# A decoder layer on one core: later batches' rows loaded behind the first batch's fills, those fills on two queues, four products at the head of TensorE's queue, new instruction orders

**Profiler page.** How to read it: one execution, slowest core, us unless ns; L and a number is a source line. 1 busy time by engine, 2 the same in 40 slices (tenths; PEclk the granted TensorE clock), 3 DMA queues, 4 the chain that set the end, 5 groups by cost and what they waited for, 6 DMA issues and landing times.

```text
span 329.8 us, 7921 instructions
## 1 busy us (share of the span) xinstructions
PE 257.2 (78%) x3121; PEld 147.7 (45%) x3121; DVE 217.0 (66%) x550; ACT 166.6 (51%) x246; POOL 133.2 (40%) x229
## 2 busy tenths in 40 slices
PE   2939799998999999999989968769857148999000
...
GB/s 174 230 204 235 126 128 67 74 132 121 2 42 125 168 60 10 139 202 86 58 38 121 130 123 135 95 45 55 1 33 34 13 8 129 18 41 40 43 245 127
DMA packets 32020, 31.79 MB, mean 96 GB/s; under 512 B 8537, under 2 KB 26506, under 8 KB 31728
## 3 DMA queue, kind: packets, MB, share of 16 engines
...
...
## 4 chain that ended last, share of the span: by engine, by line
PE 58%; DVE 12%; issue 8%; DMA 7%; POOL 5%; ACT 4%; SPq 3%; POOLq 0%; ACTq 0%; DVEq 0%
PE p_d L481 27%; PE p_out L481 17%; PE p_m L481 10%; POOL slots_d L1140 3%; SPq L387 3%; DMA w_qkv<-in_w_qkv_t 2%; ACT probs L752 2%; DVE negmax L958 1%; DMA slots_d<-pay,slot 1%; PE p_m L622 1%; DVE pay L1016 1%; DVE fin_stats L1046 1%; DMA stack<-parts_k 1%; DMA probs_x<-y_d 1%; PE p_m L630 1%
## 5 line engine op out<-in xcount | busy, mean ns | idle before, releaser
L752 ACT ACTIVATE probs<-p_d 128x1024 f32<-128x1024 f32 x80 | 80.3, 1026 | 27.1 <-PE p_d L481 26.8
L481 PE MATMUL p_d<-stack 64*128 64x384 bf16 (+3 forms) x512 | 67.5, 306 | 11.0 <-DVE negmax L958 3.4
L481 PE MATMUL p_d<-c_bf 64*128 64x128 bf16 (+2 forms) x1057 | 66.8, 215 | 11.5 <-DMA slots_d<-pay,slot 11.5
L481 PEld LDWEIGHTS p_d<-c_bf 64*128 64x128 bf16 (+1 forms) x1057 | 50.3, 97 | 30.8 <-issue 17.2
L958 DVE TENSOR_REDUCE negmax<-p_d 128x2 f32<-128x1024 f32 x32 | 38.8, 1223 | 13.2 <-PE p_d L481 12.7
L1140 POOL DMA_INDIRECT slots_d<-pay,slot x32 | 31.7, 991 | 38.0 <-DVE slot L926 19.5
L481 PE MATMUL p_out<-probs,v_s 128*32 128x256 f32 (+3 forms) x512 | 44.4, 442 | 0.0
L481 PEld LDWEIGHTS p_d<-stack 64*128 64x128 bf16 x512 | 25.3, 95 | 41.2 <-issue 12.1
L763 ACT ACTIVATE probs_x<-p_d 77x1024 f32<-77x1024 f32 x32 | 31.5, 1022 | 8.4 <-PE p_d L481 8.1
L960 DVE TENSOR_REDUCE negmax<-p_d 128x2 f32<-128x768 f32 x32 | 30.5, 954 | 5.9 <-PE p_d L481 5.5
L804 ACT ACTIVATE probs<-p_d,b 128x256 f32<-128x256 f32 x32 | 13.2, 471 | 36.7 <-PE p_d L481 36.7
...
## 6 DMA issues: line engine op xcount, KB each, us to landing
...
```

Source lines behind the costliest of these rows:

```text
L481: return nc.tensor.matmul(dst, lhs, rhs, start=start, stop=stop)
L752: nc.scalar.activation(probs["s"][:, g % 2, u, :], two_banks(("E", b, g, u))[:].rearrange("p e n -> p (e n)"), ACT.Exp, scale=SCALE).then_ ...
```

**Starting point.**

| | kernel before |
|---|---|
| median of three runs | 336.56 us (332.16 to 340.95) |
| the profiled execution's own time | 331.73 us |
| its span in the profile | 329.8 us |
| mean granted TensorE clock, as a share of full speed | 0.927 |
| TensorE busy | 257.2 us (78%) |
| VectorE busy | 217.0 us (66%) |
| ScalarE busy | 166.6 us (51%) |
| GpSimd busy | 133.2 us (40%) |
| chain of waits: TensorE, VectorE, "issue", DMA | 58%, 12%, 8%, 7% |

**Computes.**

```python
qkv = x @ W_qkv.T
q, k, v = jnp.split(qkv, 3, axis=-1)
...
scores = jnp.einsum('bhqd,bhkd->bhqk', q, k) * scale
scores = scores - slopes * rel
scores = jnp.where(causal_mask, jnp.finfo(scores.dtype).min, scores)
weights = jax.nn.softmax(scores, axis=-1)
out = jnp.einsum('bhqk,bhkd->bhqd', weights, v)
...
x = _layernorm(x + _L0_attn_ref(x, L0_attn_W_qkv, L0_attn_W_o), axis=-1)
x = _layernorm(x + _L0_xattn_ref(x, ctx_1024, ctx_1024, ...), axis=-1)
x = _layernorm(x + _L0_ffn_ref(x, L0_ffn_Wg, L0_ffn_W1, L0_ffn_b1, L0_ffn_W2, L0_ffn_b2), axis=-1)
```

**Modification.** Four things are changed. The loads of x_t for batches 1 to 3 no longer stand at the head of SyncE's queue but are events (LX) of its list, the first of which waits until all fills of batch 0 have landed. Four of the twelve fills of batch 0 (fq:0:2, fk:0:1, fk:0:2) are issued by ScalarE instead of SyncE. TensorE begins with four bf16 products of 512 columns on a buffer that VectorE has filled with ones; they go to p_out and nobody reads them. All five lists are new: in TensorE's, the U of batch 0 come directly behind q, k and v of batch 0 and use the buffers 0, 1 and 2 in turn, and the projections of batches 1 to 3 stand between the U and E events of batch 0. Only the beginnings of the lists are shown.

```diff
 ORDER_PE = """
-q:0@M k:0@0 v:0@1 q:1@M k:1@0 v:1@M q:2@0 k:2@M q:3@1 U:0:0:0@2 U:0:0:1@2 U:0:0:2@2 U:0:0:3@2 U:0:0:4@0 U:0:1:0@2 xk:0@M U:0:1:1@0 vx:0@M
-U:0:1:2@2 U:0:1:3@0 M:0:0@M k:3@M U:0:1:4@2 U:0:2:0@0 E:0:0:0@2 U:0:2:1@0 E:0:0:1@2 U:0:2:2@1 E:0:0:2@0 U:0:2:3@2 PV:0:0:0@O E:0:0:3@0
...
+q:0@M k:0@0 v:0@1 U:0:0:0@0 U:0:0:1@1 U:0:0:2@2 U:0:0:3@0 U:0:0:4@1 q:1@M U:0:1:0@2 k:1@M U:0:1:1@0 U:0:1:2@1 v:1@M U:0:1:3@2 M:0:0@M
+U:0:1:4@0 q:2@M U:0:2:0@1 U:0:2:1@2 k:2@M E:0:0:0@0 E:0:0:1@1 vx:0@M U:0:2:2@0 E:0:0:2@2 U:0:2:3@1 M:0:1@M PV:0:0:0@O E:0:0:3@0 U:0:2:4@2
...
 ORDER_ACT = """
-qh:0 kh:0 qm:0 vc:0 km:0 qc:1 kc:1 vc:1 qc:2 kc:2 xkc:0 Mc:0:0 e:0:0:0 qc:3 e:0:0:1 kc:3 e:0:0:2 e:0:0:3 Mc:0:1 e:0:0:4 Mc:0:2 e:0:1:0
...
+qh:0 kh:0 qm:0 vc:0 km:0 fq:0:2 fk:0:1 fk:0:2 qc:1 kc:1 vc:1 Mc:0:0 qc:2 kc:2 e:0:0:0 e:0:0:1 e:0:0:2 Mc:0:1 e:0:0:3 xkc:0 e:0:0:4 e:0:1:0
...
 ORDER_DVE = """
-qr:0 kr:0 ql:0 kl:0 m:0:0:0 m:0:0:1 m:0:0:2 m:0:0:3 m:0:0:4 m:0:1:0 m:0:1:1 vxb:0 m:0:1:2 m:0:1:3 m:0:1:4 m:0:2:0 m:0:2:1 m:0:2:2 m:0:2:3
...
+qr:0 kr:0 ql:0 kl:0 m:0:0:0 m:0:0:1 m:0:0:2 m:0:0:3 m:0:0:4 m:0:1:0 m:0:1:1 m:0:1:2 m:0:1:3 m:0:1:4 m:0:2:0 m:0:2:1 vxb:0 m:0:2:2 m:0:2:3
...
 ORDER_POOL = """
-q1:1 k1:1 q2:1 k2:1 q3:1 k3:1 q4:1 k4:1 s:0:0 xk1:0 xk2:0 xk3:0 q1:2 k1:2 q2:2 k2:2 q3:2 k3:2 q4:2 k4:2 s:0:1 xk4:0 s:0:2 s:0:3 s:1:0 s:1:1
...
+q1:1 q2:1 k1:1 s:0:0 q3:1 k2:1 q4:1 k3:1 k4:1 s:0:1 xk1:0 s:0:2 xk2:0 xk3:0 xk4:0 q1:2 k1:2 q2:2 k2:2 s:0:3 q3:2 k3:2 q4:2 k4:2 s:1:0 s:1:1
...
 ORDER_SP = """
-fq:0:0 fk:0:0 fk:0:1 fq:0:2 fk:0:2 fq:0:1 consts rows fq:1:0 fk:1:0 fq:1:1 fk:1:1 fq:1:2 fk:1:2 tok:0 later d:0:0 fxk:0:1 xrows fxk:0:0
...
+fq:0:0 fq:0:1 fk:0:0 LX:1 tok:0 later consts LX:2 rows fq:1:0 d:0:0 xrows LX:3 fq:1:2 fk:1:1 fq:1:1 fk:1:2 d:0:1 fk:1:0 fxk:0:0 clear:0
...
@@ -266,7 +266,7 @@
         stack_in = [sem(f"stack_in{i}") for i in range(2)]
         xq_in = [sem(f"xq_in{i}") for i in range(2)]
         xk_in = sem("xk_in")
-        tok_in = sem("tok_in")
+        tok_in, warmed = sem("tok_in"), sem("warmed")
         nm_step = {k: sem(f"nm_step_{k}") for k in "sx"}
         max_in = {"s": [sem(f"max_in{g}") for g in range(NG)], "x": [sem(f"max_in_x{h}") for h in range(2)]}
         norm_step = sem("norm_step")
@@ -358,6 +358,22 @@
         def rows(t, i):
             return t[i * S:(i + 1) * S, :].rearrange("(p t) d -> p t d", p=P)
 
+        def fill(engine, name, b, c):
+
+            kind, w = name[1], "qk".index(name[1])
+            home = stack[b % 2]
+            if name == "fq" and c == 0:
+
+                if b >= 2:
+                    wait_full(engine, ("E", b - 2, NG - 1, 4))
+                    engine.dma_start(home[TOP::8, 0], a["c_zero"]).then_inc(stack_in[b % 2], 16)
+            engine.wait_ge(part_out[kind], parted(kind, b, c))
+            if b >= 2:
+                wait_full(engine, ("E", b - 2, NG - 1, 4))
+            for n in range(PRODUCTS):
+                if (Q_PARTS, K_PARTS)[w][n] == c:
+                    engine.dma_start(home[n::8, w], parts[kind][:, c]).then_inc(stack_in[b % 2], 16)
+
         NORMED = [what for what in SEQUENCE["DVE"] if what[0] == "n"]
 
         @block.sync
@@ -365,26 +381,16 @@
             sp.dma_start(x_t[:, 0:S], a["x_t"][:, 0:S]).then_inc(xt_in[0], 16)
             sp.dma_start(stack[0][TOP::8], a["c_top"]).then_inc(stack_in[0], 16)
             sp.dma_start(stack[0][ALIBI::8], a["c_alibi"]).then_inc(stack_in[0], 16)
-            for b in range(1, B):
-                sp.dma_start(x_t[:, b * S:(b + 1) * S], a["x_t"][:, b * S:(b + 1) * S]).then_inc(xt_in[b], 16)
 
             for what in SEQUENCE["SP"]:
                 name, b = what[0], what[1] if len(what) > 1 else 0
                 if name in ("fq", "fk"):
-                    kind, w = name[1], "qk".index(name[1])
-                    c = what[2]
-                    home = stack[b % 2]
-                    if name == "fq" and c == 0:
-
-                        if b >= 2:
-                            wait_full(sp, ("E", b - 2, NG - 1, 4))
-                            sp.dma_start(home[TOP::8, 0], a["c_zero"]).then_inc(stack_in[b % 2], 16)
-                    sp.wait_ge(part_out[kind], parted(kind, b, c))
-                    if b >= 2:
-                        wait_full(sp, ("E", b - 2, NG - 1, 4))
-                    for n in range(PRODUCTS):
-                        if (Q_PARTS, K_PARTS)[w][n] == c:
-                            sp.dma_start(home[n::8, w], parts[kind][:, c]).then_inc(stack_in[b % 2], 16)
+                    fill(sp, name, b, what[2])
+                if name == "LX":
+
+                    if b == 1:
+                        sp.wait_ge(stack_in[0], stack_total(0))
+                    sp.dma_start(x_t[:, b * S:(b + 1) * S], a["x_t"][:, b * S:(b + 1) * S]).then_inc(xt_in[b], 16)
                 if name == "rows":
 
                     sp.dma_start(stack[1][TOP::8], a["c_top"]).then_inc(stack_in[1], 16)
@@ -499,6 +505,12 @@
                 for _ in range(count):
                     mm(bank, identb, c_bf[:, 0:4, :].rearrange("p k n -> p (k n)"))
 
+
+            pe.wait_ge(warmed, 1)
+            plain = u_sb[:, 0, :].bitcast(BF16)
+            for _ in range(4):
+                mm(p_out[:], plain[:, 0:P], plain[:, 0:S])
+
             for what in SEQUENCE["PE"]:
                 name, b = what[0], what[1]
                 if what in IDLE:
@@ -709,6 +721,9 @@
 
             for what in SEQUENCE["ACT"]:
                 name, b = what[0], what[1]
+                if name in ("fq", "fk"):
+
+                    fill(act, name, b, what[2])
                 if name in ("qh", "kh", "qm", "km"):
 
                     kind, c = name[0], "hm".index(name[1])
@@ -819,6 +834,7 @@
         @block.vector
         def _(dve):
             V = nc.vector
+            V.memset(u_sb[:, 0, :], 1.0).then_inc(warmed, 1)
 
             def spread(kind, b):
```

More of the change, by code:

```diff
@@ L43 @@
 ORDER_PE = """
-q:0@M k:0@0 v:0@1 q:1@M k:1@0 v:1@M q:2@0 k:2@M q:3@1 U:0:0:0@2 U:0:0:1@2 U:0:0:2@2 U:0:0:3@2 U:0:0:4@0 U:0:1:0@2 xk:0@M U:0:1:1@0 vx:0@M
-U:0:1:2@2 U:0:1:3@0 M:0:0@M k:3@M U:0:1:4@2 U:0:2:0@0 E:0:0:0@2 U:0:2:1@0 E:0:0:1@2 U:0:2:2@1 E:0:0:2@0 U:0:2:3@2 PV:0:0:0@O E:0:0:3@0
-U:0:2:4@1 M:0:1@M E:0:0:4@2 U:0:3:0@0 PV:0:0:1 U:0:3:1@1 PV:0:0:2 U:0:3:2@0 M:0:2@M U:0:3:3@2 E:0:1:0@1 v:2@M E:0:1:1@0 U:0:3:4@1 E:0:1:2@2
-U:1:0:0@0 PV:0:1:0 E:0:1:3@1 U:1:0:1@2 E:0:1:4@0 U:1:0:2@1 PV:0:1:1 E:0:2:0@0 U:1:0:3@2 E:0:2:1@1 PV:0:1:2 U:1:0:4@0 E:0:2:2@2 U:1:1:0@1
@@ L48 @@
[L48 to L67, removed]
@@ L68 @@
-XU:3:1:1@1 XU:3:1:2@2 XM:3:0@M XE:3:0:0@0*13 X2:2@M XM:3:1@1 XE:3:0:1@2 XE:3:0:2@0 L:2@M XE:3:0:3@1 XV:3:0:0@O*7 XE:3:1:0@0 XV:3:0:1 XE:3:1:1@1
-XE:3:1:2@0 C:2@M XE:3:1:3@2 T:3:x:0@0 XV:3:1:0@O*2 XV:3:1:1 T:3:x:1@M*3 O:3:x@M P:3:x@M X2:3@M*10 L:3@M C:3@M*17
+q:0@M k:0@0 v:0@1 U:0:0:0@0 U:0:0:1@1 U:0:0:2@2 U:0:0:3@0 U:0:0:4@1 q:1@M U:0:1:0@2 k:1@M U:0:1:1@0 U:0:1:2@1 v:1@M U:0:1:3@2 M:0:0@M
+U:0:1:4@0 q:2@M U:0:2:0@1 U:0:2:1@2 k:2@M E:0:0:0@0 E:0:0:1@1 vx:0@M U:0:2:2@0 E:0:0:2@2 U:0:2:3@1 M:0:1@M PV:0:0:0@O E:0:0:3@0 U:0:2:4@2
@@ new lines @@
+xk:0@M U:0:3:0@1 E:0:0:4@0 PV:0:0:1 U:0:3:1@2 E:0:1:0@0 M:0:2@M U:0:3:2@1 PV:0:0:2 E:0:1:1@2 U:0:3:3@0 q:3@M E:0:1:2@1 U:0:3:4@2 E:0:1:3@0
+PV:0:1:0 E:0:1:4@1 U:1:0:0@2 E:0:2:0@0 PV:0:1:1 U:1:0:1@1 E:0:2:1@2 U:1:0:2@0 PV:0:1:2 U:1:0:3@1 E:0:2:2@2 PV:0:2:0@O M:0:3@M U:1:0:4@0
+E:0:2:3@2 U:1:1:0@1 k:3@M E:0:2:4@0 U:1:1:1@2 PV:0:2:1 U:1:1:2@0 M:1:0@M U:1:1:3@1 E:0:3:0@2 PV:0:2:2 E:0:3:1@0 T:0:s:0@M E:0:3:2@2
+U:1:1:4@1 E:0:3:3@0 PV:0:3:0 U:1:2:0@2 E:0:3:4@1 U:1:2:1@0 PV:0:3:1 M:1:1@M U:1:2:2@1 E:1:0:0@2 U:1:2:3@0 v:2@M E:1:0:1@1 U:1:2:4@2 PV:0:3:2
@@ new lines @@
+E:1:0:2@0 U:1:3:0@1 PV:1:0:0@O U:1:3:1@0 E:1:0:3@1 U:1:3:2@2 T:0:s:1@M U:1:3:3@0 E:1:0:4@1 PV:1:0:1 E:1:1:0@2 U:1:3:4@1 PV:1:0:2 M:1:2@M
+E:1:1:1@0 U:2:0:0@2 O:0:s@M U:2:0:1@1 E:1:1:2@0 P:0:s@M E:1:1:3@2 PV:1:1:0 U:2:0:2@0 E:1:1:4@1 U:2:0:3@2 PV:1:1:1 E:1:2:0@0 U:2:0:4@1
+M:1:3@M PV:1:1:2 U:2:1:0@2 E:1:2:1@0 v:3@M E:1:2:2@1 U:2:1:1@0 E:1:2:3@2 PV:1:2:0@O E:1:2:4@1 U:2:1:2@0 E:1:3:0@2 PV:1:2:1 U:2:1:3@1 M:2:0@0
+E:1:3:1@2 PV:1:2:2 E:1:3:2@0 U:2:1:4@1 E:1:3:3@2 PV:1:3:0 U:2:2:0@0 E:1:3:4@1 U:2:2:1@2 PV:1:3:1 U:2:2:2@0 PV:1:3:2 X1:0@1 U:2:2:3@2 M:2:1@M
@@ new lines @@
+U:2:2:4@0 E:2:0:0@1 xq:0@M E:2:0:1@2 U:2:3:0@1 E:2:0:2@0 T:1:s:0@M E:2:0:3@2 U:2:3:1@1 PV:2:0:0@O U:2:3:2@0 E:2:0:4@1 U:2:3:3@2 T:1:s:1@M
+PV:2:0:1 E:2:1:0@0 U:2:3:4@1 E:2:1:1@2 M:2:2@M PV:2:0:2 E:2:1:2@0 U:3:0:0@1 E:2:1:3@2 PV:2:1:0 M:2:3@M XU:0:0:0@0 E:2:1:4@1 O:1:s@M
+E:2:2:0@2 XU:0:0:1@0 U:3:0:1@1 PV:2:1:1 XU:0:0:2@0 PV:2:1:2 XU:0:1:0@2 E:2:2:1@1 P:1:s@M E:2:2:2@0 U:3:0:2@1 E:2:2:3@2 PV:2:2:0@O E:2:2:4@0
+XU:0:1:1@2 PV:2:2:1 XU:0:1:2@0 XM:0:0@M E:2:3:0@1 PV:2:2:2 E:2:3:1@2 T:2:s:0@M E:2:3:2@1 U:3:0:3@0 E:2:3:3@2 PV:2:3:0 U:3:0:4@1 E:2:3:4@0
@@ new lines @@
+U:3:1:0@2 PV:2:3:1 U:3:1:1@0 X1:1@M XE:0:0:0@1 U:3:1:2@2 PV:2:3:2 XE:0:0:1@0 M:3:0@M U:3:1:3@1 XM:0:1@M U:3:1:4@2 XE:0:0:2@0 xq:1@M
```

(23 more changed lines are left out.)

38 lines of the change are left out of this document (22 added, 16 removed).

**Outcome.** Slower: a run takes 2.3% more time than it did.

Over the undisturbed runs the changed kernel took 1.0226 times as long as the kernel before (95% interval 1.0178 to 1.0274); its median was 340.85 us (338.92 to 344.07, four runs) against 335.15 us (332.16 to 340.95, four runs). The profiled execution took 341.76 us with a mean granted clock of 0.887, against 331.73 us and 0.927 before.

A forecast was written before the change was run, and what follows sets the result against it. The prediction took the chain to the first scores, then VectorE's reductions, then TensorE from about 36 to 200 us to set the pace. Gains of 3 + 1, about 4 us, led from 336.6 to 332.5 us, range 326 to 338.5 us.

The forecast's parts named there:

- the new order of the instructions behind the start: The rest of the orders, with the routing and the experts, behind the start: put at zero.
- The step of the start: First 36 us: earlier w_qkv, fills and q and k were to start the first scores some 3 us earlier.
- Two queues: Fills of batch 0: eight issued on one queue and four on another were to end about 1 us earlier.
- The four products: Start of TensorE: q and k gain about 1 us if part of the faster projections comes forward.
- one of the two cases that the prediction allowed: Start of TensorE: a pause behind the four products loses their speed-up again, so q and k gain nothing.
- The step on the moved projections: Behind the first scores: 4 to 5 us of gaps and 3 us of clock against 6.7 us moved, gaining about 1 us.
- 3 us back from the clock: Start: TensorE's clock of 0.50 between 25 and 30 us, counted as 3 us to set against the moved projections.
- The way to the other side: Moved projections land where TensorE is full, low clock remains: 6.7 us less 3 us leaves 340 us, slower by 1%.

**Why the prediction was wrong.**

The prediction forecast 332.5 us, a gain of 4 us from 336.6 us, and the kernel took 340.85 us. The 336.6 us that it started from was the median of three runs between 332.2 and 341.0 us; in the runs that the comparisons here use, at other times, the kernel before took 330.7 to 333.8 us, so 332.5 us is about what it took already.

**The main cause of the result is the new order of the instructions behind the start, which the prediction had put at zero and which cost 6 to 8 us.** With the changed kernel's start alone, up to 58 us, and the old order behind it, the kernel took 331.8 to 332.8 us, and its span was the 329.8 us of the kernel before. With the old start and only the new order behind it, it took 338.3 to 339.4 us. The changed kernel took 338.9 to 341.8 us. So the change of 2.3% comes from the lists behind 58 us, the counts of products without use that stand in them included. The four parts of the start (loads behind the fills, two queues, products in front, projections moved) did not make it; they were tried together, not one by one. Nor was it tried apart which engine's list carries the loss.

**Where the orders lose it.** Call the lists from 58 to 190 us the middle and what follows the tail. About half of the loss comes ahead of 190 us. Four executions with the new middle finished the last XV of batch 1 at 189.6 to 193.2 us, and three with the old middle at 187.2 to 188.6 us. In the changed kernel's trace two waits and a low clock stand out there, for fills of batch 2 and for a row of maxima whose transfer was issued behind two loads of expert weights:

```profile
81.39 0.39 PE L487 MATMUL p_d<-stack 64*128 64x512 bf16 x2 [3.01 <-DMA stack<-parts_q]
```

```profile
144.20 0.39 PE L487 MATMUL p_d<-stack 64*128 64x512 bf16 x2 [1.50 <-DMA stack<-nm_rows]
```

Behind the first wait the granted clock is 0.50 from 81.8 to 85.2 us. That TensorE's idle time before it fell brought it down is argued, not tested. Nor is it settled how much of the loss ahead of 190 us belongs to these two waits: another execution of the same instructions waited only 0.62 us at the first of them and was still at 189.6 us, and a third waited 0.79 us, was at the full clock from 42.3 to 144.7 us and came as late as 193.2 us. With the row of maxima sent ahead of the two loads of weights, and one clearing transfer behind the fills, an execution reached that event at 187.9 us, as early as the old order does; the times of that kernel, 335.8 and 339.7 us, lie too far apart to say more. The kernel before has a wait of 1.37 us in the place of the first one and no low clock there:

```profile
80.92 0.39 PE L481 MATMUL p_d<-stack 64*128 64x512 bf16 x2 [1.37 <-DMA stack<-parts_k]
```

What the loss ahead of 190 us goes with is the time at the low clock. The five executions with the new middle had 10.2, 13.7, 17.1, 17.1 and 20.5 us of it up to the last XV of batch 1, most of it ahead of 58 us, and finished that event at 187.95 (with the queue's two places altered), 189.64, 192.24, 192.48 and 193.17 us. The three with the old middle had 6.8, 10.2 and 13.7 us of it and were at 188.57, 187.76 and 187.15 us: their time did not rise with it. At 10.2 us the two orders are level. The stretches themselves are not fixed by the instructions: the changed kernel had them at 13.5 to 27.2 us and 81.8 to 85.2 us, and another execution of the same instructions at 15.0 to 21.9, 32.1 to 42.3 and 144.7 to 148.2 us. Eight executions make this a pattern and not a test, and why the new order should pay for these stretches where the old one does not is open.

The other half is lost behind 190 us, and there the traces differ most in the granted clock. Up to C of batch 3, the count of its rows for each expert, the changed kernel spends 27.3 us there at 0.50, in three stretches, and the kernel before 6.8 us, in two. At half clock a product takes twice as long (a projection 2.07 us against 1.02 us), so 20.5 us more of low clock are worth, by an estimate from these two, up to 10 us of work where TensorE is the limit; the tail grew by 5.7 us, from 69.1 to 74.8 us. With the old tail behind the new middle it was 69.8 us. Over all executions the old tail took 68.3 to 69.8 us, with 6.8 to 10.2 us at the low clock, and the new one 72.3 to 74.8 us, with 17.1 to 30.7 us. But among the five with the new tail the time hardly follows the clock (72.5 us with 17.1 us of it, 73.4 us with 30.7 us), so how much of the tail's loss the low clock makes is open too. With the new tail alone behind the old middle the kernel took 3.7 us more than the kernel before, and the low clock was back. The two rows from 200 to 220 us of the kernel before (us, busy us of TensorE, its weight loads, VectorE, ScalarE and GpSimd, granted clock, DMA share, GB/s), where the changed one has a clock of 0.73 and 0.58:

```profile
200.00:210.00 10.00, 8.65 (x59) 3.50 (x55) 7.20 (x28) 6.11 (x9) 3.59 (x4) 1.00 0.47 146
210.00:220.00 10.00, 6.41 (x97) 3.66 (x89) 9.27 (x36) 1.17 (x2) 4.77 (x8) 1.00 0.18 54
```

The kernel before was at full clock there though TensorE was busy for only 6.85 us between 190 and 200 us, less than the 7.80 us in the changed kernel. Busy time alone does not tell when the clock falls. Ten products in place of three, ahead of the transposition of batch 1's rows for the experts, with the transposition before them on a free buffer, halved the long stretch from 13.7 to 6.9 us and moved it back by 8 us. This is one execution, but the four with the new tail and without these products all have a stretch of 13.7 to 17.0 us there. That speaks for filled idle time acting on the clock. The Trainium skill, TensorE: Matmul & The Clock Gate, section on the clock gate, says that the low clock is the default and that activity releases it; the trace of that run agrees, the low stretch being 6.9 us with the products and 13.7 us without. The kernel's time did not clearly follow, since a later stretch of 6.8 us gave part of it back. Why the new list falls at 204.7 us and the old one does not is not settled.

**The step of the start was mis-sized, from 3 us to nothing.**

- w_qkv was to land 0.5 to 1 us sooner with three loads out of its way. It took 5.72 us instead of 5.45 us. The three loads were not what it waited for.
- Two queues were to end the fills 1 us earlier. The last fill was issued about 2 us earlier (14.24 us against 16.09 us) and landed 4.10 us after its issue instead of 2.37 us, so the first scores came at 18.38 us, where they had come at 18.51 us. The train of issues only looked like the limit: seven other fills were still in flight when the last one was issued, where there had been three. The Trainium skill, DMA: Bandwidth & Descriptors, section on queues, rings and completion order, says that the queues of SyncE and ScalarE are rings on the same 16 DMA engines. The trace fits that: what was won at the issue was lost at the landing.
- The four products were to bring the faster clock forward, perhaps. The two matmuls of the first projection took 2.07 us, as the 2.08 us of before, after 3.17 us of idle time behind the products. This was one of the two cases that the prediction allowed, and it is the one that came.

**The step on the moved projections was nearly right in its balance, not in its parts.** Moving six projections behind the first scores was to gain 1 us, and the whole start came out level within about 1 us. With the five early U pieces on three buffers in turn, the fifth was done at 22.56 us instead of 25.96 us. But TensorE was then idle for 7.23 us ahead of the first scores, where the projections had run before, and the clock fell at 13.5 us and stayed low for 13.7 us, instead of 10.2 us from 22.5 us on. The prediction counted 3 us back from the clock. In fact two projections took 2.07 and 2.08 us each at the low clock, where one had taken 1.02 us at the full one. At the end of E of batch 0 the changed kernel was 1.7 us ahead (65.82 us against 67.53 us), and the kernel with the new start alone ended level. That moving the projections away from the gap cost clock is not shown: ahead of 58 us the clock was low for 6.8 to 17.1 us in the five executions with the new start, and for 10.2 to 17.1 us in the three with the old one.

**The way to the other side** that the prediction named, 340 us, has the right number by luck, for a wrong reason. It had the moved projections land where TensorE is full and cost 3.7 us on top of 336.6 us; the runs show that the start, moved projections and all, costs nothing, and that the changed kernel is some 7 to 8 us slower than the kernel before. That a worse order in the tail could add to it was said beside it, without a size; a worse order is what came, in the middle as much as in the tail.
